# A 16-channel block-circulant mixing done on 32 rows in four row groups, with a transposed output and the plain operand in fp32

## The chip, the cores and the metric

One core of a Trainium2 chip runs the kernel; the metric is device microseconds of one execution, the median of three runs. Engines are named as the profile names them: PE (TensorE; PEld its weight loads), DVE (VectorE), ACT (ScalarE), POOL (GpSimd), SP (which issues the transfers). DMA queues move data between DRAM and SBUF; matmul results land in PSUM banks of 128 × 512 fp32 words.

## The reference

The input x is 16 images of 16 channels of 512 × 512 fp32. Two residual layers follow one another:

```python
# layer 0: a 3x3 convolution whose kernel is mixed per image from 3 experts
x = x + conv3x3_reflect(groupnorm8(x), softmax(mean(groupnorm8(x)) @ fc_w.T + fc_b) . w_experts) + bias
# layer 1: a complex 3x3 convolution over the spectrum
X = rfftn(groupnorm8(x), axes=(-2, -1))
Yr = conv(Xr, wr) - conv(Xi, wi) + b_real
Yi = conv(Xr, wi) + conv(Xi, wr) + b_imag
x = x + irfftn(Yr + 1j * Yi, axes=(-2, -1))
```

A convolution over the spectrum is, in the image, a product with a smooth function of the row and column: three functions per axis (1, a cosine, a sine). So layer 1 becomes, for each image row, a mixing of the 16 channels with weights that depend on the row, applied to three products of x (the plain one, by a cosine of the column, by a sine of the column), and a correction for the spectrum's edge.

## The kernel before

An image stays in SBUF as 64 strips of 8 rows: 128 partitions (16 channels, and 8 rows of each) by 512 columns, stored as even and odd parts of the left and right half (2 × 2 × 128). At the start, in a prologue, the kernel builds one set of mixing weights per strip: 6 matrices of 128 × 128 (three kinds of product, and two partners: the same column and the mirrored one), each as a half-precision high part and a low part, and stores them to DRAM. `strip_weights` (L682 to L688) computes them on DVE, ACT rounds the high part (L524), POOL subtracts for the low part (L315), SP stores (L217); DVE takes the statistics of image 0 in the same loop (L693).

Then a loop over 16 images: routing (softmax, small matmuls), the convolution of the 64 strips on PE in fp32 (L410, L411), a stretch between the stages for statistics, edge rows and bias, and the mixing of the 64 strips. The program is written by hand engine by engine; each engine runs its own list in order and waits on semaphores. The change is in the mixing, whose turn for strip k is, by engine:

- PE: `beta` (L485): 36 half-precision matmuls of 128 × 128 × 128, x stationary, weights moving, so the output has columns on the partitions (transposed); three pairs of halves (high-high, high-low, low-high) for each of the three products and four column quarters. Then 9 half-precision matmuls with the weights stationary and 512 columns moving (L492), then 4 fp32 matmuls (L499, 2 passes each) that turn beta's copy back, mirrored, into the same bank, and one for the edge row (L502). The last counts `y_done`.
- ACT: the high half of the plain operand for strip k+1 (`x_high`, L577), beta's copy from PSUM (L613), the high halves of the two products (L581, L583), the normalised x of strip k+2 (L570, L571), the copy of the finished output out of PSUM (L622, L624).
- DVE: the low halves (L898 for the plain operand, L903 and L905 for the products; the last counts `x_ready`, on which the next strip's `beta` waits), `unfold` of strip k−1 (L715 to L720), the statistics of the next image (L693), the products for strip k+2 (L888 to L894).
- SP: the load of a strip's weights (416 KB, two slots), the store of a finished strip, the load of the next image's strip (L282, L271, L289).

Matrices of a strip mix channels of one row only, so with 128 partitions of (channel, row) they hold a few nonzero places spread over all 128 rows.

Of the kernel before, what the change touches and what calls it, by code (L numbers as in the profile page):

```python
# [29 lines left out]
P = 128  # L30
C = 16
# [13 lines left out]
WJ = 6 * P + P // 2  # L45
# [9 lines left out]
g1_nps g1_norm bias_added bterm_mm g1_fh g1_fl g1_fm waits_passed consts_loaded em_copied bases_built wj_built  # L55
left_edges edges_ready conv_done half_ready fold_done acc_zeroed rows_summed rows_kept sel4_built accc_done accs_done sq_done s_done sj_kept
stats_read x0f_ready x0h_ready xcf_ready xsf_ready xch_ready xsh_ready x_ready beta_done bt_ready y_done
# [8 lines left out]
def emit(nc, x, e_main, e_halo, bias, fcw, fcb, d_all, gf_raw, em, frow, trig, hmat, hmat16, modt, gavg, ghalo, ident, sel,  # L66
# [3 lines left out]
    with ExitStack() as ctx:  # L70
# [6 lines left out]
        for name in SEMS:  # L77
# [4 lines left out]
        w_loaded = [sem(f"w_loaded{i}") for i in range(2)]  # L82
# [14 lines left out]
        g1m = sb("g1m", [P, P])  # L97
        ghm = sb("ghm", [P, 96])
# [11 lines left out]
        wring = sb("wring", [P, 2, 7, P])  # L110
        wflat = wring[:].rearrange("k v t n -> k v (t n)")
        w16 = wring[:].bitcast(F16).rearrange("k v t (h n) -> k v t h n", h=2)
# [4 lines left out]
        bfull = hflat[:, 0:2 * W].rearrange("k (v a b c) -> k v a b c", v=2, a=2, b=2)  # L117
# [30 lines left out]
        bases = x1[:, 0:5].rearrange("k a b c d -> k (a b c d)")[:, 0:18 * P].rearrange(  # L148
            "k (u t n) -> k u t n", u=3, t=6)
        dall = x1[:, 5:10].rearrange("k a b c d -> k (a b c d)")[:, 0:18 * P].rearrange(  # L150
            "k (r a e n) -> k r a e n", r=2, a=3, e=3)

        wf = x1[:, 10:14].rearrange("k a b c d -> k (a b c d)")[:, 0:12 * P].rearrange(
            "k (v t n) -> k v t n", v=2, t=6)

        bdiag, brow = x1[0:32, 14, 0, 0], x1[0:32, 15]

# [4 lines left out]
        MXL, RS48, SH48 = 34, 44, 45  # L162
# [4 lines left out]
        def ps(name):  # L167
            return ctx.enter_context(nc.psum_tensor(name, [P, W], F32))
        cps = [ps(f"cps{i}") for i in range(4)]
# [7 lines left out]
        o5 = out.rearrange("b c (j d) n -> b j c d n", d=D)  # L177

        const_dmas = [
            (emain[:], e_main), (biast[:], bias), (fcwt[:], fcw), (fcbt[:], fcb),  # L180
            (dall, d_all), (djt[:, :, :, 0], d_all[:, :, :, 0]), (djt[:, :, :, 1], d_all[:, :, :, 2]),
            (gfr[:], gf_raw), (fsel[:], fselt), (bdiag, brow_w), (brow, frow), (tr[:], trig), (hm[:], hmat), (h16[:], hmat16), (mod[:], modt), (g1m[:], gavg),
# [23 lines left out]
        def _(sp):  # L206
            for dst, src in const_dmas:
                sp.dma_start(dst, src).then_inc(s["consts_loaded"], 16)
# [27 lines left out]
            def image(b, more):  # L236
# [57 lines left out]
                if more:  # L294
                    load_first(b + 1)
# [776 lines left out]
```

## Time and profile before

| | us |
|---|---|
| median of 3 runs (10125.1, 10138.18, 10134.15) | 10134.15 |
| the profiled execution | 10121.0 |
| its span | 10119.2 |
| PE busy | 9686.3 (96%) |
| DVE busy | 8955.0 (88%) |
| ACT busy | 5707.6 (56%) |
| POOL busy | 462.3 (5%) |
| granted clock, mean | 0.985 |

The page's shares are means over all stages. A stage is read by itself from a table of stretches: busy time of each engine in that stretch, the count of instructions, the clock that PE was granted (1.00 is 2.4 GHz, 0.50 is 1.2 GHz) and the share of the DMA queues. In a timeline, each row has the start and the duration in us, the engine, the line of the kernel, the operation and its tiles; records of one line that follow one another are drawn together with their count (x36). The start of the next row of the engine, not the end of this one, tells how long the engine was held, since instructions overlap at their ends.

### The profile page before, as it was taken

The numbers are of one execution on the slowest core, as the hardware profiler recorded it, in microseconds if no ns is written. First come the engines' busy times: TensorE is split into PE (matmuls) and PEld (weight loads), VectorE is DVE, ScalarE is ACT, GpSimd is POOL, SyncE is SP. The second block draws the span as 40 slices with busy tenths as digits, with TensorE's granted clock in tenths as the row PEclk, the third lists the DMA queues.
The fourth block names the chain that finished last, engine by engine and source line by source line (L and its number), as shares of the span: only waits on it lengthen the run. The fifth ranks groups of instructions, "written<-read, shape, count | busy, mean of one in ns | idle before, by whom it ended". The sixth has DMA issues, their size and how long they took to land.

```text
span 10119.2 us, 246631 instructions
## 1 busy us (share of the span) xinstructions
PE 9686.3 (96%) x67970; PEld 5875.5 (58%) x67970; DVE 8955.0 (88%) x26325; ACT 5707.6 (56%) x14658; POOL 462.3 (5%) x1637
## 2 busy tenths in 40 slices
PE   0899999999999999999999999999999999999999
PEld 0365574755647466474655747556475664746557
DVE  8898898988989898898988989889898888989888
ACT  1365573755647466474655737556374664746557
POOL 4100000000000000000000000000000000000000
PEclk9999999999999999999999999999999999999999
DMA  5455464554646445464554645545364454645534
GB/s 173 125 152 152 127 179 117 162 145 134 171 110 182 137 143 161 118 182 128 150 153 126 180 118 163 146 134 171 108 181 137 142 162 116 181 130 149 156 109 134
DMA packets 758897, 1477.93 MB, mean 146 GB/s; under 512 B 124928, under 2 KB 127152, under 8 KB 758528
## 3 DMA queue, kind: packets, MB, share of 16 engines
q1 hardware_dynamic: 758656, 1474.66, 51.5%
q8 instruction: 158, 2.59, 0.1%
q14 instruction: 83, 0.68, 0.0%
HBM read 1180.59 MB, written 295.70 MB: 146 GB/s over the span
## 4 chain that ended last, share of the span: by engine, by line
PE 44%; DVE 38%; issue 13%; DVEq 1%; POOL 1%; DMA 1%; ACT 1%; SPq 0%; ACTq 0%; POOLq 0%
PE cps L410 26%; PE cps L411 9%; DVE xparts L905 6%; DVE yp L715 6%; DVE bst L693 5%; DVE acc L888 3%; DVE acc L889 3%; DVE acc L894 3%; DVE acc L893 3%; PE pj L396 3%; DVE xparts L903 2%; DVE halo L720 2%; PE cps L485 2%; DVE halo L719 1%; PE cps L492 1%
## 5 line engine op out<-in xcount | busy, mean ns | idle before, releaser
L410 PE MATMUL cps<-xs,wc 128*128 128x512 f32 x6144 | 2833.0, 596 | 15.9 <-POOL halo L335 15.5
L485 PEld LDWEIGHTS cps<-wring,xparts 128*128 128x128 f16 x36864 | 2087.1, 98 | 363.8 <-issue 213.3
L485 PE MATMUL cps<-wring,xparts 128*128 128x128 f16 x36864 | 2251.0, 220 | 43.1 <-DVE xparts L905 9.8
L492 PE MATMUL cps<-xparts,wring 128*128 128x512 f16 x9216 | 2156.2, 379 | 0.0
L410 PEld LDWEIGHTS cps<-xs,wc 128*128 128x128 f32 x6144 | 1138.6, 189 | 1585.2 <-issue 1584.5
L549 ACT ACTIVATE yp<-cps 128x256 f32<-128x256 f32 x1024 | 648.8, 634 | 2387.2 <-PE cps L411 2387.2
L492 PEld LDWEIGHTS cps<-xparts,wring 128*128 128x128 f16 x9216 | 858.9, 98 | 845.7
L570 ACT ACTIVATE acc<-x,sm 128x256 f32 (+1 forms) x1024 | 615.2, 601 | 1274.5 <-DVE xparts L905 1274.5
L499 PEld LDWEIGHTS cps<-hm,halo 128*128 128x128 f32 x8192 | 1075.5, 192 | 147.3
L499 PE MATMUL cps<-hm,halo 128*128 128x128 f32 x8192 | 1079.5, 275 | 0.0
L411 PE MATMUL cps<-halo,wh 96*128 96x512 f32 x2048 | 1047.4, 592 | 0.0
L788 DVE SCALAR_TENSOR_TENSOR x<-cps,sm,yp 128x256 f32 x1024 | 495.6, 484 | 558.6 <-ACT yp L549 424.3
L804 DVE SCALAR_TENSOR_TENSOR junk<-x,tr 128x128 bf16<-128x128 f32 x4096 | 945.3, 287 | 0.0
L794 DVE SCALAR_TENSOR_TENSOR acc<-x,mod,acc 128x512 f32<-128x512 f32 x1024 | 770.2, 752 | 135.8
L797 DVE SCALAR_TENSOR_TENSOR acc<-x,mod,acc 128x512 f32<-128x512 f32 x1024 | 763.9, 746 | 0.0
L903 DVE TENSOR_TENSOR xparts<-acc,xparts 128x512 f16<-128x512 f32 x1024 | 701.9, 685 | 35.9 <-ACT xparts L581 35.0
L715 DVE TENSOR_TENSOR yp<-yp,x 128x512 f32<-128x512 f32 x1024 | 701.5, 685 | 3.6 <-ACT yp L624 3.6
L693 DVE BATCH_NORM_STATS2 bst<-xs 128x512 f32 (+1 forms) x1024 | 703.1, 687 | 0.0
L905 DVE TENSOR_TENSOR xparts<-acc,xparts 128x512 f16<-128x512 f32 x1024 | 701.3, 685 | 0.0
L898 DVE TENSOR_TENSOR xparts<-acc,xparts 128x512 f16<-128x512 f32 x1024 | 701.1, 685 | 0.0
L411 PEld LDWEIGHTS cps<-halo,wh 96*128 96x128 f32 x2048 | 389.5, 190 | 491.6 <-issue 491.6
L622 ACT ACTIVATE yp<-cps,bj 128x128 f32<-128x128 f32 x2048 | 617.0, 350 | 60.3 <-PE cps L502 60.3
(180 smaller groups left out, 11179.0 us busy)
## 6 DMA issues: line engine op xcount, KB each, us to landing
xs<-in_x SPq DMA_DIRECT2D x2048, 256.0 KB, 3.5
wring<-wj_scratch SPq DMA_DIRECT2D x1024, 416.0 KB, 3.1
out<-halo SPq DMA_DIRECT2D x1024, 256.0 KB, 2.9
halo<-in_x SPq DMA_DIRECT2D x3072, 64.0 KB, 2.6
wj_scratch<-wring SPq DMA_DIRECT2D x64, 384.0 KB, 2.3
wj_scratch<-in_em SPq DMA_DIRECT2D x1, 2048.0 KB, 10.7
x<-in_d_all SPq DMA_DIRECT2D x1, 1152.0 KB, 6.2
djt<-in_d_all SPq DMA_DIRECT2D x2, 384.0 KB, 7.2
```

The costliest lines, as they stand in the source:

```text
L410: nc.tensor.matmul(cps[u][:], wc[:, t], xs[:, u // 2, u % 2, t:t + W], start=t == 0, stop=False)
L411: nc.tensor.matmul(cps[u][:], wh[:], halo[0:96, u // 2, u % 2, 2:2 + W], start=False, stop=True).then_inc(s["conv_done"], 1)
L485: last = nc.tensor.matmul(cps[v][:, (2 * sg + p) * P:(2 * sg + p + 1) * P], x16[:, v, t, hs, sg, p], w16[:, v, 3 + t, hmv], start=(n, t) = ...
L492: nc.tensor.matmul(cps[2 + v][:], w16[:, v, t, hs], x16[:, v, t, hmv].rearrange("k a b c -> k (a b c)"), start=(n, t) == (0, 0), stop=False)
L499: nc.tensor.matmul(cps[2 + v][:, o:o + P], bfull[:, v, sg, p], hm[:, sg, p], start=False, stop=False)
L693: nc.vector.bn_stats(bst[:, i], xs[:, v, w, 1:1 + W]).then_inc(s["stats_read"], 1)
L715: tt(yp[:, v], yp[:, v], x1[:, i], ALU.add).then_inc(s["yr_ready"], 1)
L794: stt(acc[:, 1], xf, mod[:, 0, bass.ds(i, 1)], acc[:, 1], ALU.mult, ALU.add).then_inc(s["accc_done"], 1)
L797: stt(acc[:, 2], xf, mod[:, 1, bass.ds(i, 1)], acc[:, 2], ALU.mult, ALU.add).then_inc(s["accs_done"], 1)
L804: last = stt(junk2[:, 2 * t + p], x1[:, i, 1, p], 1.0, tr[:, t, p], ALU.mult, ALU.mult, accum_out=sjt[:, 2 * t + p, u:u + 1])
L903: tt(x16[:, v, 1, 1], xf[:, 1], x16[:, v, 1, 0], ALU.subtract)
L905: tt(x16[:, v, 2, 1], xf[:, 2], x16[:, v, 2, 0], ALU.subtract).then_inc(s["x_ready"], 1)
```

## The change

The order of a strip's 128 partitions becomes (row, channel): the convolution's weights and a number of constants are rearranged by DVE at the start, so that the convolution delivers this order, and the output is stored from it. Two rows of 16 channels are then 32 neighbouring partitions, and a strip's mixing matrix falls into four blocks of 32 × 32; both partners stand side by side, so a block's moving operand is 64 columns wide. The weights of a strip shrink to 32 columns each (192 words per strip instead of 768; 128 KB with the edge row, four slots).

In the mixing, `columns(k)` runs for each of four column quarters and four row groups of 32 partitions: one fp32 matmul (plain product, with x and weights in fp32, 2 passes) and six half-precision matmuls (two products, three pairs of halves). x is stationary (32 rows, 128 columns), the output is transposed and lies in four PSUM banks, one for each row group. ACT copies all of it (128 × 1024 words) to SBUF as `tcols`. `rows_back(k)` turns it back: four fp32 matmuls with an identity for the same column, four with the mirror, and the edge row; it stands one strip later in PE's list. `x_high`, its low half and beta's copy are gone; `unfold` lags by two strips, the output's copy by one.

In PE's list of one mixing turn, before (names: `cps0` to `cps3` the PSUM banks, `wring` the strip's weights, `xparts` the operands, `halo` beta's copy, `hm` the mirror):

```order
L485 MATMUL cps1<-wring,xparts 128x128 [waits w_loaded1,x_ready]
L485 MATMUL cps1<-wring,xparts 128x128 x35
L492 MATMUL cps3<-xparts,wring 128x512 [waits yp_ready]
L492 MATMUL cps3<-xparts,wring 128x512 x8
L499 MATMUL cps3<-hm,halo 128x128 [waits bt_ready]
L499 MATMUL cps3<-hm,halo 128x128 x3
L502 MATMUL cps3<-f16,wring 128x512 [waits f_ready]
```

This is one strip whole. After, the end of one strip's `columns` (whose quarter of 4 and 24 matmuls stands four times in a turn), `rows_back`, and the start of the next strip's `columns` (`tps` the four banks of the columns, `tcols` their copy, `pj` and `pbf` the output banks, `idm` the identity):

```order
L508 MATMUL tps<-wring,xparts 128x64 x4
L515 MATMUL tps<-wring,xparts 128x64 x24
L527 MATMUL pj<-idm,tcols 128x128 [waits yp_ready,t_copied]
L527 MATMUL pj<-idm,tcols 128x128 x3
L531 MATMUL pj<-hm,tcols 128x128 x4
L534 MATMUL pj<-f16,wring 128x512 [waits f_ready]
L508 MATMUL tps<-wring,xparts 128x64 [waits t_copied,w_loaded3,x_ready]
L508 MATMUL tps<-wring,xparts 128x64 x3
L515 MATMUL tps<-wring,xparts 128x64 x24
```

The 36 matmuls over 128 rows and the 9 wide ones have become 112 over 32 rows. The copy on which L527 waits is that of the strip before.

In ACT's list of one mixing turn, before (`acc` the products, `yp` the output):

```order
L577 ACTIVATE xparts<-acc 128x512 [waits x0f_ready,y_done]
L613 ACTIVATE halo<-cps1 128x512 [waits beta_done]
L581 ACTIVATE xparts<-acc 128x512 [waits xcf_ready]
L583 ACTIVATE xparts<-acc 128x512 [waits xsf_ready]
L570 ACTIVATE acc<-x1,sm 128x256 [waits x_ready]
L571 ACTIVATE acc<-x1,sm 128x256
L622 ACTIVATE yp<-cps3,bj 128x128 [waits y_out_ready,y_done]
L622 ACTIVATE yp<-cps3,bj 128x128
L624 ACTIVATE yp<-cps3 128x256
L577 ACTIVATE xparts<-acc 128x512 [waits x0f_ready,y_done]
```

The high halves of the products stand behind beta's copy here, which waits for L485 alone. After:

```order
L661 ACTIVATE tcols<-tps 128x4x8x32 [waits y_done,t_done]
L620 ACTIVATE xparts<-acc 128x512 [waits xcf_ready,t_done]
L622 ACTIVATE xparts<-acc 128x512 [waits xsf_ready]
L613 ACTIVATE xparts<-x1,sm 128x256 [waits x_ready,t_done]
L614 ACTIVATE xparts<-x1,sm 128x256
L646 REGISTER_ALU [waits y_done]
L648 ACTIVATE yp<-pj,bj 128x128 [waits y_out_ready]
L648 ACTIVATE yp<-pj,bj 128x128
L650 ACTIVATE yp<-pj 128x256
L661 ACTIVATE tcols<-tps 128x4x8x32 [waits y_done,t_done]
```

The copy out of PSUM (L661) has moved ahead of both products' high halves and waits for all of `columns`; L577 is gone, and the output's copies (L648, L650) are those of the strip before.

```diff
--- before.py
+++ after.py
-WJ = 6 * P + P // 2
+NW = 4 * C
+WJ = 3 * NW + P // 2
...
+        xn = xparts[:, :, 0].rearrange("k v (a b c) -> k v a b c", a=2, b=2)
+        wring = sb("wring", [P, UN, WJ])
+        whalf = wring[:].bitcast(F16)
+        wplain = wring[:, :, 0:NW]
+        w16 = whalf[:, :, 2 * NW:6 * NW].rearrange("k v (t h a n) -> k v t h a n", t=2, h=2, a=2)
+        wmix = whalf[:, :, 2 * NW:6 * NW].rearrange("k v (t h n) -> k v t h n", t=2, h=2)
+        wedge = whalf[:, :, 6 * NW:6 * NW + P]
+        tcols = sb("tcols", [P, 2, 8, P])
...
-        bfull = hflat[:, 0:2 * W].rearrange("k (v a b c) -> k v a b c", v=2, a=2, b=2)
...
+        tps = ctx.enter_context(nc.psum_tensor("tps", [P, 4 * W], F32))
+        cps = [tps[:, W * i:W * (i + 1)] for i in range(4)]
...
+        ybank = (pbf, pj)
...
+        o5 = out.rearrange("b c (j d) n -> b j d c n", d=D)
...
+                        sp.dma_start(wring[:, u], scratch[i]).then_inc(w_loaded[u], 16)
+
+                        if not (isinstance(it, int) and it == 0):
+                            store(b, i - 4, u % 2)
...
+                    nc.gpsimd.tensor_copy(wedge[:, v].rearrange("k (d o) -> k d o", d=D),
+                                          emall[:, it * UN + u].rearrange("k (o d) -> k d o", d=D))
+                    nc.gpsimd.tensor_tensor(w16[:, v, :, 1], wf[:, v].rearrange("k (a t) n -> k t a n", a=2)[:, 1:3],
+                                            w16[:, v, :, 0], ALU.subtract).then_inc(s["wj_built"], 1)
...
+                def columns(k, u, count):
+
+                    v = u % 2
+                    pe.wait_ge(s["x_ready"], k + 2)
+                    pe.wait_ge(w_loaded[u], count)
+                    pe.wait_ge(s["t_copied"], k + 1)
+                    for sg in range(2):
+                        for p in range(2):
+                            for q in range(4):
+                                rows = slice(32 * q, 32 * q + 32)
+                                o = W * q + 4 * C * (2 * sg + p)
+                                nc.tensor.matmul(tps[:, o:o + 4 * C], xn[rows, v, sg, p], wplain[rows, u],
+                                                 start=True, stop=False)
+                            for t in range(2):
+                                for n, (hs, hmv) in enumerate(PAIRS):
+                                    for q in range(4):
+                                        rows = slice(32 * q, 32 * q + 32)
+                                        o = W * q + 4 * C * (2 * sg + p)
+                                        last = nc.tensor.matmul(tps[:, o:o + 4 * C], x16[rows, v, 1 + t, hs, sg, p],
+                                                                wmix[rows, u, t, hmv], start=False,
+                                                                stop=(t, n) == (1, 2))
+                    last.then_inc(s["t_done"], 1)
...
+                def rows_back(k, u):
+
+                    v = u % 2
+                    yb = ybank[v]
+                    pe.wait_ge(s["t_copied"], k + 2)
+                    pe.wait_ge(s["yp_ready"], k + 1)
+                    for m in range(4):
+                        nc.tensor.matmul(yb[:, m * P:(m + 1) * P], tcols[:, v, 2 * m], idm[:], start=m == 0, stop=False)
+                    for sg in range(2):
+                        for p in range(2):
+                            o = (2 * sg + 1 - p) * P
+                            nc.tensor.matmul(yb[:, o:o + P], tcols[:, v, 2 * (2 * sg + p) + 1], hm[:, sg, p],
+                                             start=False, stop=False)
+                    pe.wait_ge(s["f_ready"], b + 2)
+                    nc.tensor.matmul(yb[:], wedge[:, u], f16[:].rearrange("k a b c -> k (a b c)"), start=False,
+                                     stop=True).then_inc(s["y_done"], 1)
...
+                        columns(k, u, (b * IT + it + 1) * 16)
+                        if not (isinstance(it, int) and it == 0 and u == 0):
+                            rows_back(k - 1, (u - 1) % UN)
+                turns(pe, mix_turn, peel_first=True)
+                rows_back(b * NS + NS - 1, UN - 1)
...
+                    wkinds = wf[:, u % 2].rearrange("k (a t) n -> k t a n", a=2)
+                    nc.scalar.activation(wplain[:, u % 2].rearrange("k (a n) -> k a n", a=2), wkinds[:, 0], ACT.Copy)
+                    nc.scalar.activation(w16[:, u % 2, :, 0], wkinds[:, 1:3], ACT.Copy).then_inc(s["wh_ready"], 1)
...
-                def normalise(k, i):
-                    act.wait_ge(s["x_ready"], k + 1)
-                    nc.scalar.activation(xf[:, 0, 0], x1[:, i, 0], ACT.Identity, scale=col(RSX), bias=col(NB1))
-                    nc.scalar.activation(xf[:, 0, 1], x1[:, i, 1], ACT.Copy, scale=col(RSX)).then_inc(
+                def normalise(k, i, v):
+                    act.wait_ge(s["t_done"], k + 1)
+                    act.wait_ge(s["x_ready"], k)
+                    nc.scalar.activation(xn[:, v, 0], x1[:, i, 0], ACT.Identity, scale=col(RSX), bias=col(NB1))
+                    nc.scalar.activation(xn[:, v, 1], x1[:, i, 1], ACT.Copy, scale=col(RSX)).then_inc(
...
-                def x_high(k, v):
-                    act.wait_ge(s["y_done"], k + 1)
-                    act.wait_ge(s["x0f_ready"], k + 1)
-                    nc.scalar.activation(x16[:, v, 0, 0], xf[:, 0], ACT.Copy).then_inc(s["x0h_ready"], 1)
...
-                        if not (last and u == UN - 1):
-                            x_high(k + 1, 1 - v)
-                        act.wait_ge(s["beta_done"], k + 1)
-                        nc.scalar.activation(bfull[:, v].rearrange("k a b c -> k (a b c)"), cps[v][:],
-                                             ACT.Copy).then_inc(s["bt_ready"], 1)
+                        act.wait_ge(s["t_done"], k + 3)
+                        act.wait_ge(s["y_done"], k + 3)
+                        nc.scalar.activation(tcols[:, v].rearrange("k m (q n) -> k q m n", q=4),
+                                             tps[:].rearrange("k (q m n) -> k q m n", q=4, n=2 * C)[:, :, 0:8],
+                                             ACT.Copy).then_inc(s["t_copied"], 1)
                         if not (last and u == UN - 1):
                             products_high(k + 1, 1 - v)
                         if not (last and u >= UN - 2):
-                            normalise(k + 2, i + 2)
-                        act.wait_ge(s["y_done"], k + 3)
-                        act.wait_ge(s["y_out_ready"], k + 1)
-                        for p in range(2):
-                            nc.scalar.activation(yp[:, v, 0, p], cps[2 + v][:, p * P:(p + 1) * P], ACT.Identity,
-                                                 scale=1.0 / SY, bias=bj[:, p, bass.ds(i, 1)])
-                        nc.scalar.activation(yp[:, v, 1].rearrange("k a b -> k (a b)"), cps[2 + v][:, HW2:W], ACT.Copy,
-                                             scale=1.0 / SY).then_inc(s["yp_ready"], 1)
-                turns(act, mix_turn, peel_last=True)
+                            normalise(k + 2, i + 2, v)
+                        if not (isinstance(it, int) and it == 0 and u == 0):
+                            keep_output(k - 1, i - 1, 1 - v)
+                turns(act, mix_turn, peel_first=True, peel_last=True)
+                keep_output(b * NS + NS - 1, NS - 1, 1)
...
+                    unfold(n * NS - NS - 2, NS - 2, 0, (n * (NS // 2) - NS // 2) * 16)
...
-                def x_low(k, v):
-                    dve.wait_ge(s["x0h_ready"], k + 1)
-                    tt(x16[:, v, 0, 1], xf[:, 0], x16[:, v, 0, 0], ALU.subtract)
...
                         if not (last and u == UN - 1):
-                            x_low(k + 1, 1 - v)
-                        if not (last and u == UN - 1):
                             products_low(k + 1, 1 - v)
-                        if not (first and u == 0):
-                            unfold(k - 1, i - 1, 1 - v, (b * (NS // 2) + it * 2 + (u - 1) // 2 + 1) * 16)
+                        if not (first and u < 2):
+                            unfold(k - 2, i - 2, v, (b * (NS // 2) + it * 2 + (u - 2) // 2 + 1) * 16)
                         if more:
                             stats(i, u // 2, u % 2, 2 * b * IT + 2 * IT + it + 1)
```

## Rows read from the trace of the kernel before

**Rows 1.** Table of stretches: prologue, one mixing, the last mixing.

```profile
core 0: us, PE busy (x) PEld busy (x) DVE busy (x) ACT busy (x) POOL busy (x), PEclk, DMA share, GB/s
0.00:282.40 282.40, 2.07 (x2) 0.49 (x2) 252.75 (x261) 57.10 (x67) 130.09 (x70) 1.00 0.53 170
1172.40:1508.60 336.20, 333.34 (x3458) 250.12 (x3455) 323.94 (x694) 249.40 (x570) 0.00 (x0) 0.99 0.61 176
9794.00:10113.40 319.40, 319.38 (x3407) 249.66 (x3406) 286.86 (x624) 245.43 (x562) 0.00 (x0) 1.00 0.45 134
```

**Rows 2.** Edge row matmul L502, 1176 to 1509 us: min/median/max ns, first and last start.

```profile
L502 PE MATMUL cps<-f,wring x64: 379/379/379, 1179.1 to 1508.2; 128*128 128x512 f16 x64
```

**Rows 3.** The same line in the last image.

```profile
L502 PE MATMUL cps<-f,wring x63: 379/379/379, 9799.3 to 10113.0; 128*128 128x512 f16 x63
```

**Rows 4.** Timeline of VectorE, one strip: start, duration, line, tiles.

```profile
7504.35 0.69 DVE L898 TENSOR_TENSOR xparts<-acc,xparts 128x512 f16<-128x512 f32 x1
...
7505.55 0.69 DVE L905 TENSOR_TENSOR xparts<-acc,xparts 128x512 f16<-128x512 f32 x1
7506.15 0.69 DVE L715 TENSOR_TENSOR yp<-yp,x 128x512 f32<-128x512 f32 x1
...
7507.66 0.69 DVE L693 BATCH_NORM_STATS2 bst<-xs 128x512 f32 x1
7508.27 0.41 DVE L888 TENSOR_TENSOR acc<-acc,tr 128x256 f32<-128x256 f32 x1
...
7509.60 0.68 DVE L898 TENSOR_TENSOR xparts<-acc,xparts 128x512 f16<-128x512 f32 x1
```

**Rows 5.** Timeline of the prologue, line L688.

```profile
99.65 2.17 DVE L688 SCALAR_TENSOR_TENSOR x<-x,mod 128x768 f32<-128x768 f32 x1
...
103.48 2.17 DVE L688 SCALAR_TENSOR_TENSOR x<-x,mod 128x768 f32<-128x768 f32 x1
```

**Rows 6.** Timeline of ScalarE, the same strip.

```profile
7507.78 0.38 ACT L624 ACTIVATE yp<-cps 128x256 f32<-128x256 f32 x1
...
7508.59 0.60 ACT L613 ACTIVATE halo<-cps 128x512 f32<-128x512 f32 x1
7509.09 0.62 ACT L581 ACTIVATE xparts<-acc 128x512 f16<-128x512 f32 x1
7509.72 0.63 ACT L583 ACTIVATE xparts<-acc 128x512 f16<-128x512 f32 x1
```

**Rows 7.** Timeline of TensorE, the same strip.

```profile
7504.96 1.05 PE L499 MATMUL cps<-hm,halo 128*128 128x128 f32 x8
7505.85 0.38 PE L502 MATMUL cps<-f,wring 128*128 128x512 f16 x1
7506.38 2.18 PE L485 MATMUL cps<-wring,xparts 128*128 128x128 f16 x36
7508.39 2.10 PE L492 MATMUL cps<-xparts,wring 128*128 128x512 f16 x9
```

**Rows 8.** Timeline of TensorE between convolution and mixing, narrow fp32 passes.

```profile
1150.49 1.06 PE L396 MATMUL pj<-x,selm 128*32 128x512 f32 x8
1151.49 1.06 PE L420 MATMUL pf<-acc,selm 128*48 128x512 f32 x2
...
1157.46 0.43 PE L433 MATMUL pstat<-sm,selm 128*48 128x1 f32 x6
1157.75 0.23 PE L434 MATMUL pstat<-sm,selm 128*48 128x1 f32 x2
...
1158.78 2.86 PE L443 MATMUL pj<-xparts,djt 128*128 128x64 f32 x24
```

**Rows 9.** Table of stretches around the clock's change, and the first L485.

```profile
1158.00:1166.00 8.00, 7.67 (x61) 6.83 (x61) 6.61 (x29) 3.50 (x8) 1.27 (x1) 1.00 0.00 0
1166.00:1176.30 10.30, 10.30 (x51) 7.02 (x50) 4.98 (x13) 3.63 (x9) 0.00 (x0) 0.50 0.01 2
1176.30:1200.00 23.70, 23.68 (x239) 17.56 (x237) 21.17 (x45) 17.27 (x40) 0.00 (x0) 1.00 0.51 149
...
1172.42 4.00 PE L485 MATMUL cps<-wring,xparts 128*128 128x128 f16 x36
```

More of the change, by code:

```diff
@@ L81, in emit @@
         halo_loaded = [sem(f"halo_loaded{i}") for i in range(2)]
-        w_loaded = [sem(f"w_loaded{i}") for i in range(2)]
+        w_loaded = [sem(f"w_loaded{i}") for i in range(UN)]
         w_stored = [sem(f"w_stored{i}") for i in range(2)]
@@ L281, in mix_turn @@
                         sp.wait_ge(s["y_done"], b * NS + i + 1)
-                        sp.dma_start(wflat[:, u % 2, 0:WJ], scratch[i]).then_inc(w_loaded[u % 2], 16)
-                        if not (isinstance(it, int) and it == 0 and u < 3):
-                            store(b, i - 3, (u + 1) % 2)
+                        sp.dma_start(wring[:, u], scratch[i]).then_inc(w_loaded[u], 16)
+                        if not (isinstance(it, int) and it == 0):
+                            store(b, i - 4, u % 2)
                         if more:
@@ L359, in _ @@
             pe.wait_ge(s["consts_loaded"], CONSTS)
-            nc.tensor.matmul(pf[:], bdiag, brow.rearrange("k a b c -> k (a b c)"), start=True, stop=True).then_inc(
+            pe.wait_ge(s["orders_built"], 1)
+            nc.tensor.matmul(pf[:], border, brow.rearrange("k a b c -> k (a b c)"), start=True, stop=True).then_inc(
                 s["bterm_mm"], 1)
             pe.sem_inc(s["conv_done"], 4)
-            pe.sem_inc(s["y_done"], 2)
+            pe.sem_inc(s["y_done"], 4)
+            pe.sem_inc(s["t_done"], 2)
             def keep_warm(n):
@@ L374, in image @@
                 nc.tensor.matmul(pstat[:, 0:1], g1m[:], col(MV0), start=True, stop=True)
+                nc.tensor.matmul(pstat[:, 9:10], g1x[:], col(MV0), start=True, stop=True)
                 nc.tensor.matmul(pstat[0:96, 1:2], ghm[:], col(MV0), start=True, stop=True).then_inc(s["g0_mean"], 1)
@@ L425, in image @@
                 pe.wait_ge(s["g1_m1"], b + 1)
-                nc.tensor.matmul(pstat[:, 16:18], g1m[:], sm[:, M1:M1 + 2], start=True, stop=True).then_inc(s["g1_ps"], 1)
+                nc.tensor.matmul(pstat[:, 16:18], g1n[:], sm[:, M1:M1 + 2], start=True, stop=True).then_inc(s["g1_ps"], 1)
                 pe.wait_ge(s["accs_done"], b * NS + NS + 1)
@@ L602, in image, with keep_output @@
                 act.wait_ge(s["g1_bj"], b + 1)
+                def keep_output(k, i, v):
+                    yb = ybank[v]
+                    act.wait_ge(s["y_done"], k + 5)
+                    act.wait_ge(s["y_out_ready"], k + 1)
+                    for p in range(2):
+                        nc.scalar.activation(yp[:, v, 0, p], yb[:, p * P:(p + 1) * P], ACT.Identity,
+                                             scale=1.0 / SY, bias=bj[:, p, bass.ds(i, 1)])
+                    nc.scalar.activation(yp[:, v, 1].rearrange("k a b -> k (a b)"), yb[:, HW2:W], ACT.Copy,
+                                         scale=1.0 / SY).then_inc(s["yp_ready"], 1)
                 def mix_turn(it):
-                    last = isinstance(it, int)
+                    last = isinstance(it, int) and it == IT - 1
                     for u in range(UN):
```

159 lines of the change are left out of this document (79 added, 80 removed).

## The prediction

> **What bounds the kernel now.** I read first the table of stretches [rows 1]. The prologue (0 to 282.4 us) keeps VectorE busy for 252.75 of 282.40 us and TensorE for 2.07, so building the strip weights is VectorE's. In the mixing of one image (1172.4 to 1508.6) TensorE is busy for 333.34 and VectorE for 323.94 of 336.20 us: two engines are full together. In the last image's mixing, where no statistics of a next image are taken, TensorE stays full (319.38 of 319.40) and VectorE falls to 286.86. The edge row matmul comes once per strip, so it gives the period: (1508.2 − 1179.1)/63 = 5.22 us in an ordinary image, (10113.0 − 9799.3)/62 = 5.06 in the last [rows 2, 3]. The first is VectorE's own queue: the x_low of one strip starts at 7504.35 and the next at 7509.60, with nothing idle between [rows 4]. The second is TensorE's sum. With 960 strips in the fifteen ordinary images, 0.1 us per strip is 96 us; that is the term to get right.
>
> **What the change removes.** Prologue: the weights built per strip shrink from 768 to 192 words. VectorE now starts one strip's second product every 103.48 − 99.65 = 3.83 us [rows 5]. Of that, the two products take some 3.2, and the statistics' 0.6 stay. A quarter of 3.2 is 0.8, so the queue alone would need 1.4; but the two products, ScalarE's two copies, POOL's copy and subtraction and the store form a chain over two buffers, with the waits between engines unchanged in number. I take 2.1 per strip (bounds 1.4 and 3.0). In front of the loop stand some 20 new VectorE copies that reorder constants, and the edge table is loaded before the loop: estimated 8 us. Term: 64 × (3.83 − 2.1) − 8 = **−103 us** (−148 to −45).
>
> Mixing, VectorE: x_low (L898) goes. It and the two products_low take 7506.15 − 7504.35 = 1.80 us, 0.60 each; the unfold takes 1.51, the statistics 0.61, the products 1.33 [rows 4]. So VectorE's queue falls from 5.25 to **4.65** per strip, the new floor; 4.77 with the hand-over between ScalarE's second half and the subtraction showing.
>
> Mixing, ScalarE: x_high and the 512-wide copy of beta go, a copy of 1,024 PSUM columns comes. Its price is not in the trace; the 128x512 copy's next instruction starts 0.50 later, the 128x256 one takes 0.38 [rows 6], so 1,024 columns take 0.96 (bounds 0.9 and 1.2). ScalarE's total stays near 3.8 per strip and doesn't bound.
>
> Mixing, TensorE: before, a turn is L485's 36, L492's 9, the 8 passes of L499 and L502: 5.06. After, `columns` is 16 fp32 and 96 half-precision matmuls on 32 rows each, 64 columns streamed: with two passes for fp32, 128 pairs of a load and a pass. `rows_back` is 8 fp32 matmuls of 128 columns (16 passes) and the edge row. L499's 8 passes take 7505.85 − 7504.96 = 0.89 to the next line's start [rows 7], and the edge row, 512 columns at L492's rate, 2.10/9 = 0.23; so rows_back takes 2 × 0.89 + 0.23 = **2.0**. That is known; `columns` is not. A whole-array fp32 pass takes 0.11 at 128 columns (0.89/8) and hardly another time at 64: L443's 24 take 2.86 with the last one's drain [rows 7, 8]. If the four row groups run beside one another, the fp32 part is 8 such steps (four places × two passes) of 0.112: 0.90. Each half-precision step of four row groups costs between 0.028 (half of L485's 0.056 for 128 columns, 2.01/36 from its start to L492's [rows 7]) and the whole 0.056; 24 steps: 0.67 to 1.34. With a tail of 0.2 for the last result, T = 1.77 to 2.44 us. That groups can run beside one another is seen in L396, four groups of 32 columns: its eight 512-column fp32 passes take 1.06 together, and L420's two, with 48 columns each, take 1.06 as well [rows 8]. That is of column groups, not of rows, and I choose T = **1.9**, nearer the low end.
>
> TensorE alone would then need 3.9, so it no longer bounds. What is late next is a **ring** over three engines, which the order shows: ScalarE's copy of the columns stands ahead of products_high of the next strip, VectorE subtracts after that, and TensorE's next columns wait for these halves. Before, beta and the 9 wide matmuls kept TensorE busy meanwhile (2.10, 0.89 and 0.23 us); now rows_back covers only 2.0 us. One trip round: T, hand-over 0.03 (L485 ends at 7508.56, L613 starts at 7508.59 [rows 6, 7]), copy 0.96, first half 0.63 [rows 6], hand-over 0.08 (the mean of the two others), first subtraction 0.60, second 0.69 [rows 4], hand-over to TensorE 0.13 (7506.24 to 7506.38 [rows 4, 7]): T + 3.12 = **5.02 us** against 5.22, and above VectorE's 4.65 to 4.77. TensorE idles some 1.1 us per strip. Term: 960 × 0.20 = **−200 us**; by the bounds of T, 4.89 to 5.56 per strip: −320 to +325. Last image: 64 × 0.04 = −3.
>
> Added per image: the pipeline is one step deeper, so at its start and end a strip's rows_back (2.0), the output's three ScalarE instructions and a second unfold (1.51) stand uncovered, partly beside one another: **+4 us**, 16 times: +64 (bounds 0 and, for a whole extra turn, +80). The convolution's instructions are the same in number and shape: nothing. The weights' load falls by two thirds and was hidden anyway: nothing; if the ring shortens, 4 slots in place of 2 cover it.
>
> **Sum.** 10121.0 (the profiled execution; 13 below the median shown) − 103 − 200 − 3 + 64 = 9879; with the 13 us, 9,892. Written by the ring's length L, in this frame: total = 4,750 + 1,024 × L, and no change is at L = 5.26, so T = 2.14.
>
> **A rule that speaks against it.** L433's six one-column passes take 0.29 until L434 starts, 0.049 each [rows 8], so a pass is not free however little it streams. The Trainium skill, "TensorEngine Tiling (Array Packing)", Instruction Overhead, says that each matmul costs some 60 cycles, that one column is no quicker than 60, and that tiling should not be taken out of a dimension that is already small. By that rule, an estimate from its figure at 2.4 GHz, 128 passes take 3.2 us, the ring 6.3, and the kernel about 11,200 us. The row's 0.049 agrees in kind and is longer than these 60 cycles (0.025 us); it is of fp32 passes over the whole array, and no row here shows small half-precision passes. By the rule, rival 2 comes true, at its milder price.
>
> **Rivals.**
> 1. *The ring eats the gain.* T is 2.15 to 2.35 (half-precision steps at the whole 0.056), or the hand-overs cost 0.1 more each. For it: nothing in the trace shows loads at half price. L = 5.2 to 5.4: 10,075 to 10,280, about the time before.
> 2. *The four row groups don't overlap* (this ends slower). Each of 128 passes takes its own turn at the front of TensorE. With the tail of 0.2, 0.015 each gives T = 2.1 and loses nothing, and it decides from there up: at L485's half, 0.028, T = 3.8, L = 6.9, 11,800; at L433's 0.049, T = 6.5, L = 9.6, 14,600. For it: L433. Against: L396. The part of it that says the change doesn't do what it says: groups share one queue.
> 3. *The clock doesn't stay up.* Ahead of the mixing the granted clock is 1.00 from 1158 to 1166 us, 0.50 from there to 1176.3, and 1.00 after it [rows 9]: 2.4, 1.2 and again 2.4 GHz. It fell after 8 us in which TensorE was busy for 7.67, but with short passes (L443's 64 columns among them), and rose within the first strip of 128-row work; L485's 36 took 4.00 there in place of 2.18 [rows 7, 9]. After the change, a turn has 2.0 us of full work, short passes on 32 rows and 1.1 us idle. Against: the convolution and the mixing so far hold 1.00. At the low clock TensorE's turn is 1.84 × 3.9 = 7.2, all strips: 12,100; a third of them: 10,630.
> 4. *The longer loop body* (112 short matmuls per strip) has its instructions fetched late. No row prices it; an assumed 0.6 per strip is 10,500. Against: the loop before shows no such wait; its body was smaller.
>
> **How the numbers follow.** Forecast 0.55 (9,640 to 10,075), rival 1 0.17, rival 2 0.13, rival 3 0.10, rival 4 0.05. I forecast the likeliest, 9,890. The low end 9,650 is VectorE's floor of 4.77; the high end 10,800 takes in rival 1, 4, a partial clock loss and the mild end of rival 2, and leaves out some 0.15 above and 0.03 below; the forecast's own range is 9,640 to 10,075. A change under 0.2% (20 us) can't be told from none here. Faster: 0.55 and a third of rival 1, 0.60; same: 0.05; slower: the rest, 0.35.
>
> **What would show it.** Right: the prologue ends near 180 us; the edge row matmul's period is 4.85 to 5.15 us; TensorE idle about 1 us per strip ahead of the first columns, released by the last subtraction; VectorE over 90% busy; granted clock 1.00; the columns span 1.75 to 2.2 us. Wrong: columns over 2.2 us (rival 1 or 2, by their spacing), granted clock under 0.95 in the mixing (rival 3), idle time on TensorE within the columns that nothing releases (rival 4). If VectorE has no idle time at a period near 4.7, the ring was too pessimistic.

## The result: 10,014 us against 10,130, and the profile after

The changed kernel takes 10,014.3 us (10,012.0 to 10,016.3 in 4 runs) against 10,129.7 (4 runs) of the kernel before: ratio 0.9884, interval 0.9869 to 0.9900. It is faster, as forecast, but by 115 us (1.2%) instead of 240; the time lies within the range of 9,650 to 10,800. The profiled execution spans 10,014.1 us against 10,119.2.

First the page and, of the mixing of one image and of the last, the table of stretches (columns as in [rows 1]):

```profile
PE 8753.9 (87%) x161186; PEld 5804.4 (58%) x161186; DVE 8281.7 (83%) x25336; ACT 5476.4 (55%) x13698; POOL 394.9 (4%) x1701
...
L508 PE MATMUL tps<-wring,xparts 32*128 32x64 f32 x32768 | 1888.9, 294 | 930.0 <-DVE xparts L971 930.0
...
L661 ACT ACTIVATE tcols<-tps 128x1024 f32<-128x1024 f32 x1024 | 1049.5, 1025 | 1437.1 <-PE tps L515 1437.1
...
L969 DVE TENSOR_TENSOR xparts<-acc,xparts 128x512 f16<-128x512 f32 x1024 | 709.1, 692 | 537.0 <-ACT xparts L620 537.0
```

```profile
0.00:188.90 188.90, 2.07 (x3) 0.52 (x3) 117.14 (x281) 32.30 (x131) 53.65 (x134) 1.00 0.61 162
464.90:794.50 329.60, 271.24 (x9281) 243.56 (x9280) 290.80 (x628) 237.23 (x508) 0.00 (x0) 0.99 0.47 121
9676.40:10006.70 330.30, 272.10 (x9280) 244.38 (x9280) 252.20 (x565) 237.21 (x507) 0.00 (x0) 0.98 0.30 73
```

Against [rows 1] no engine is full in the mixing now: TensorE is busy for 271 of 330 us, VectorE for 291. The page says who waits for whom, and it is a circle: the first columns (L508) for VectorE's last subtraction, 930 us in all; the copy (L661) for the last columns; the first subtraction (L969) for ScalarE's high half. The edge row's starts give the period; it alternates between two banks, so this is every second strip:

```profile
L534 PE MATMUL pj<-f,wring x31: 379/379/379, 491.7 to 794.1; 128*128 128x512 f16 x31
...
L534 PE MATMUL pj<-f,wring x32: 379/379/379, 9693.7 to 10006.3; 128*128 128x512 f16 x32
```

(794.1 − 491.7)/60 = 5.04 us, and (10006.3 − 9693.7)/62 = 5.04 in the last image, against 5.22 and 5.06 [rows 2, 3]. That the two are equal now, though the last image takes no statistics on VectorE (0.61 us per strip [rows 4]), already says that VectorE's queue does not set the period. One trip round the ring, from the timelines:

```profile
477.51 0.45 PE L508 MATMUL tps<-wring,xparts 32*128 32x64 f32 x8
...
479.43 1.16 PE L527 MATMUL pj<-idm,tcols 128*128 128x128 f32 x8
...
482.55 0.45 PE L508 MATMUL tps<-wring,xparts 32*128 32x64 f32 x8 [0.86 <-DVE xparts L971]
...
479.56 1.02 ACT L661 ACTIVATE tcols<-tps 128x1024 f32<-128x1024 f32 x1 [1.05 <-PE tps L515]
480.48 0.62 ACT L620 ACTIVATE xparts<-acc 128x512 f16<-128x512 f32 x1
...
481.21 0.69 DVE L969 TENSOR_TENSOR xparts<-acc,xparts 128x512 f16<-128x512 f32 x1 [2.21 <-ACT xparts L620]
481.81 0.68 DVE L971 TENSOR_TENSOR xparts<-acc,xparts 128x512 f16<-128x512 f32 x1
```

Columns 477.51 to 479.43, 1.92 us (forecast 1.9); to the copy 0.13; copy 0.92; high half and hand-over 0.73; first subtraction 0.60; second and hand-over 0.74: 5.04 us, where 5.02 was forecast. TensorE's idle time, 0.86 us, is the rest beside rows_back.

So where did the missing 125 us go? The profiled spans differ by 105 us where the prediction's sum has 242, so in this frame 137 us are to be found. The profiled span by stages (starts of the first routing matmul, of the first convolution matmul, of L485 or L508, of the edge rows; the means are over images 0 to 14, for routing 1 to 15):

| | before | after | difference |
|---|---|---|---|
| prologue, to the first routing matmul | 284.4 | 188.9 | −95.5 |
| an image, routing to routing (mean of 15) | 615.2 | 613.7 | −1.45 × 15 = −21.8 |
| of that: 63 periods | 63 × 5.225 | 63 × 5.031 | −12.2 |
| of that: first columns or beta to first edge row | 5.9 | 12.9 | +7.1 |
| of that: routing, to the convolution | 14.3 | 17.5 | +3.2 |
| of that: convolution, to the first columns or beta | 263.8 | 264.6 | +0.8 |
| the last image to the end | 607.4 | 619.5 | +12.1 |

The mixing's steady state won what was forecast, and each image gave ten of its twelve microseconds back at its two ends. The first is at the start of the mixing:

```profile
467.17 0.40 PE L515 MATMUL tps<-wring,xparts 32*128 32x64 f16 x24
470.66 0.71 PE L508 MATMUL tps<-wring,xparts 32*128 32x64 f32 x8 [3.08 <-DVE xparts L971]
...
474.01 2.08 PE L527 MATMUL pbf<-idm,tcols 128*128 128x128 f32 x8
...
477.51 0.45 PE L508 MATMUL tps<-wring,xparts 32*128 32x64 f32 x8
```

```profile
457.50:464.90 7.40, 7.40 (x19) 3.59 (x19) 3.19 (x10) 1.30 (x3) 0.00 (x0) 0.50 0.01 2
464.90:467.60 2.70, 2.68 (x129) 2.55 (x128) 1.03 (x2) 1.53 (x4) 0.00 (x0) 0.70 0.00 0
467.60:470.70 3.10, 0.04 (x4) 0.04 (x4) 2.20 (x5) 2.95 (x5) 0.00 (x0) 0.88 0.00 0
470.70:474.00 3.30, 3.30 (x128) 3.22 (x128) 1.84 (x5) 0.00 (x0) 0.00 (x0) 0.50 0.02 5
474.00:477.50 3.50, 3.50 (x25) 3.17 (x17) 1.73 (x3) 2.95 (x5) 0.00 (x0) 0.61 0.02 5
```

After strip 0's columns there is no rows_back yet to do. TensorE stands idle for 3.08 us, the granted clock then is 0.50 (1.2 GHz), and strip 1's columns take 3.35 us instead of 1.92, rows_back of strip 0 3.50 instead of 2.0. The wait and the two slow pieces are 3.1 + 1.4 + 1.5 = 6.0 of the 7.1 us. In this image, and in three more, the clock rose during strip 0's columns and fell again in the wait; in the other 12 of the 16 images it is 0.50 from ahead of the mixing on and does not rise before the wait. In all 16 it is back at 1.00 only 11.6 to 14.3 us after the first columns, where before it was so 0.8 to 3.9 us after the first L485.

The second is in the routing. TensorE, of the kernel before and then of the changed one:

```profile
901.15 0.59 PE L381 MATMUL pstat<-fcwt,pmb 128*128 128x3 f32 x2 [2.52 <-DVE pmb L748]
...
907.24 2.53 PE L368 MATMUL pbf<-h 128*128 128x512 f16 x11
910.29 2.84 PE L410 MATMUL cps<-xs,wc 128*128 128x512 f32 x6 [0.52 <-POOL halo L335]
```

```profile
802.14 0.58 PE L402 MATMUL pstat<-fcwt,pmb 128*128 128x3 f32 x2 [3.92 <-DVE pmb L816]
802.59 4.43 PE L388 MATMUL pbf<-h 128*128 128x512 f16 x10
807.11 1.44 PE L408 MATMUL pstat<-sm,wc 128*128 128x1 f32 x6
...
808.84 4.85 PE L388 MATMUL pbf<-h 128*128 128x512 f16 x11
```

The second unfold stands between the variance and the broadcast (`pmb`) that TensorE waits for, and the wait grows from 2.52 to 3.92 us, by that unfold's 1.4. Behind it the eleven filler matmuls (which nobody reads) take 4.85 us, at the low clock, where they took 2.53 before. In eight images the low clock reaches into the convolution, whose first 6 us have a granted clock of 0.72 to 0.76 there (before, 0.89 at the least); from its first to its last matmul these images take 239.0 to 239.6 us, the others 237.4 to 238.5. That is most of the table's +0.8.

### The profile page after: what moved, and what is told of

It reads as the page before. It is cut to its first block, busy times and chain, and to the rows that moved or that the text cites. A ratio compares the mean times of both kernels' runs of the same rounds, so it can differ in the third digit from the quotient of the medians.

```text
span 10014.1 us, 436345 instructions
## 1 busy us (share of the span) xinstructions
PE 8753.9 (87%) x161186; PEld 5804.4 (58%) x161186; DVE 8281.7 (83%) x25336; ACT 5476.4 (55%) x13698; POOL 394.9 (4%) x1701
## 4 chain that ended last, share of the span: by engine, by line
PE 46%; DVE 28%; issue 13%; ACT 7%; DVEq 2%; DMA 2%; SPq 1%; ACTq 0%; POOL 0%; POOLq 0%
PE tps L432 27%; PE tps L433 9%; DVE yp L781 6%; ACT xparts L620 6%; DVE xparts L969 5%; DVE bst L759 5%; DVE acc L959 3%; DVE acc L958 3%; PE pj L418 3%; PE tps L508 2%; DVE xparts L971 2%; DVE halo L786 2%; PE tps L515 1%; DVE halo L785 1%; PE pf L486 1%
## 5 line engine op out<-in xcount | busy, mean ns | idle before, releaser
L432 PE MATMUL tps<-xs,wc 128*128 128x512 f32 x6144 | 2846.7, 599 | 27.0 <-POOL halo L353 27.0
L508 PE MATMUL tps<-wring,xparts 32*128 32x64 f32 x32768 | 1888.9, 294 | 930.0 <-DVE xparts L971 930.0
L508 PEld LDWEIGHTS tps<-wring,xparts 32*128 32x128 f32 x32768 | 1530.4, 187 | 1318.9 <-DVE xparts L971 965.8
L432 PEld LDWEIGHTS tps<-xs,wc 128*128 128x128 f32 x6144 | 1142.7, 189 | 1601.4 <-issue 1601.3
L661 ACT ACTIVATE tcols<-tps 128x1024 f32<-128x1024 f32 x1024 | 1049.5, 1025 | 1437.1 <-PE tps L515 1437.1
L515 PE MATMUL tps<-wring,xparts 32*128 32x64 f16 x98304 | 1682.1, 190 | 0.0
L515 PEld LDWEIGHTS tps<-wring,xparts 32*128 32x128 f16 x98304 | 1638.3, 103 | 0.1
L969 DVE TENSOR_TENSOR xparts<-acc,xparts 128x512 f16<-128x512 f32 x1024 | 709.1, 692 | 537.0 <-ACT xparts L620 537.0
L433 PE MATMUL tps<-halo,wh 96*128 96x512 f32 x2048 | 1048.2, 592 | 0.0
L971 DVE TENSOR_TENSOR xparts<-acc,xparts 128x512 f16<-128x512 f32 x1024 | 700.7, 684 | 0.0
L620 ACT ACTIVATE xparts<-acc 128x512 f16<-128x512 f32 x1024 | 636.8, 622 | 0.0
L622 ACT ACTIVATE xparts<-acc 128x512 f16<-128x512 f32 x1024 | 633.8, 619 | 0.0
L527 PE MATMUL pbf<-idm,tcols 128*128 128x128 f32 x4096 | 607.7, 293 | 0.0
```

Of the source, the lines that this page charges most:

```text
L432: nc.tensor.matmul(cps[u], wc[:, t], xs[:, u // 2, u % 2, t:t + W], start=t == 0, stop=False)
L433: nc.tensor.matmul(cps[u], wh[:], halo[0:96, u // 2, u % 2, 2:2 + W], start=False, stop=True).then_inc(s["conv_done"], 1)
L508: nc.tensor.matmul(tps[:, o:o + 4 * C], xn[rows, v, sg, p], wplain[rows, u], start=True, stop=False)
L515: last = nc.tensor.matmul(tps[:, o:o + 4 * C], x16[rows, v, 1 + t, hs, sg, p], wmix[rows, u, t, hmv], start=False, stop=(t, n) == (1, 2))
L620: nc.scalar.activation(x16[:, v, 1, 0], xf[:, 1], ACT.Copy).then_inc(s["xch_ready"], 1)
L661: nc.scalar.activation(tcols[:, v].rearrange("k m (q n) -> k q m n", q=4), tps[:].rearrange("k (q m n) -> k q m n", q=4, n=2 * C)[:, :, 0: ...
```

## The experiments

The theory: A, the period is the ring of columns, copy, high half and subtractions, and the gain is lost at the two ends, by a wait and by the low clock that goes with it. The rivals are named with each run. Ratios are to the kernel before (10,122 to 10,130 us in these comparisons); the changed kernel's is 0.9884. The ratios of runs 2, 3 and 4 lie 0.002 below it, and their intervals overlap with its own (0.9869 to 0.9900), so what these three show is read from their traces.

**1. The ring cut.** In ScalarE's turn the high halves go ahead of the copy:

```diff
+                        if not (last and u == UN - 1):
+                            products_high(k + 1, 1 - v)
                         act.wait_ge(s["t_done"], k + 3)
                         act.wait_ge(s["y_done"], k + 3)
                         nc.scalar.activation(tcols[:, v]...
-                        if not (last and u == UN - 1):
-                            products_high(k + 1, 1 - v)
```

> In ScalarE's turn the high halves of the next strip's products stand ahead of the copy of the columns; nothing else changes. Theory A (the period of 5.03 us is the ring of columns, copy, first high half, two subtractions): the halves no longer wait for the copy, so the ring is cut and VectorE's own 4.65 to 4.8 us is the next limit; 1,024 strips times 0.23 to 0.38 and 1 to 3 us per image at the first strip give 9,570 to 9,770 us against 10,014. Rival B (the period is set by something else: TensorE's own work with its loads, or transfers): within 20 us of 10,014.

Measured: 9,703.8 us (9,702.2 to 9,708.3), ratio 0.9586 (0.9570 to 0.9602), 310 us below the changed kernel. The same engines do the same work, in another order on one of them, so rival B falls. Of the 313 us by which its span is shorter, some 287 lie in the periods and 27 ahead of the first edge rows. The edge row's starts, in one image and in the last:

```profile
L534 PE MATMUL pj<-f,wring x31: 379/379/380, 1085.2 to 1371.7; 128*128 128x512 f16 x31
...
L534 PE MATMUL pj<-f,wring x32: 379/379/379, 9432.3 to 9693.9; 128*128 128x512 f16 x32
```

The period is (1371.7 − 1085.2)/60 = 4.78 us, and (9693.9 − 9432.3)/62 = 4.22 in the last image. Now the statistics' 0.6 us make a difference: VectorE has become the limit, and its timeline of one strip shows it but for 0.16 us:

```profile
3602.11 0.69 DVE L969 TENSOR_TENSOR xparts<-acc,xparts 128x512 f16<-128x512 f32 x1 [0.16 <-ACT xparts L620]
3602.72 0.69 DVE L971 TENSOR_TENSOR xparts<-acc,xparts 128x512 f16<-128x512 f32 x1
...
3606.89 0.69 DVE L969 TENSOR_TENSOR xparts<-acc,xparts 128x512 f16<-128x512 f32 x1 [0.16 <-ACT xparts L620]
```

**2. Strip 1's halves earlier.** Only the first strips of each image are touched:

```diff
                 normalise(b * NS + 1, 1, 1)
+                products_high(b * NS + 1, 1)
                 act.wait_ge(s["g1_frows"], b + 1)
...
                 sin_product(b * NS + 1, 1)
+                products_low(b * NS + 1, 1)
                 dve.wait_ge(s["g1_fl"], n)
```

> Only the halves of strip 1 of each image are made earlier: the high halves ahead of ScalarE's edge rows, the low halves ahead of VectorE's; the turns of the loop stay. Theory A (of the 7.0 us that the edge row's first start is late by, 2 to 3 are TensorE's wait of 3.1 us for strip 1's operands, and 1.4 and 1.5 the low clock in that strip's columns and rows_back): 16 times 2 to 5 us, 9,935 to 9,980 us. Rival B (the 7 us are only the strip by which the pipeline is deeper): 10,014 within 15 us.

Measured: 9,983.8 us (9,982.6 to 9,989.3), ratio 0.9862 (0.9846 to 0.9879): 30 us below the changed kernel, 4 short of the expectation's weaker end. The wait goes from 3.1 to 1.2 us, but strip 1's columns still run at the low clock:

```profile
1074.70:1078.00 3.30, 3.30 (x129) 3.27 (x128) 1.53 (x3) 1.53 (x4) 0.00 (x0) 0.50 0.00 0
1078.00:1079.40 1.40, 0.19 (x17) 0.06 (x5) 0.92 (x2) 1.20 (x2) 0.00 (x0) 0.50 0.00 0
1079.40:1082.70 3.30, 3.30 (x128) 3.23 (x128) 1.43 (x4) 0.71 (x2) 0.00 (x0) 0.50 0.02 5
```

In 13 of the 16 images, this one among them, the clock is low ahead of the wait already; in the three in which it had risen it fell all the same. So a shorter wait alone does not keep the clock. The first edge row comes 2.0 us earlier per image (10.96 us after the first columns, 12.93 in the changed kernel), but the 63 periods behind it are 0.9 us longer, with more of the low clock among them (61 us in all 16 images, 7 in the changed kernel). The mixing as a whole is 1.1 us shorter, 17 of the 30 us; the rest lies mainly in the convolution and the routing, which this run leaves as they were. So the wait's 1.9 us are not all won in the total.

**3. The wait filled.** `keep_warm(13)` between `columns` of strip 0 and of strip 1.

> 13 half-precision matmuls of 512 columns that nobody reads, into a free bank, once per image between the columns of strip 0 and those of strip 1, where TensorE waits 3.1 us for operands. The wait stays. Theory A (the low clock there costs 1.4 us in the columns of strip 1 and 1.5 in rows_back of strip 0): at the high clock the 13 take 2.8 us and fit the wait, 16 times 1.5 to 2.9 us are won, 9,967 to 9,990 us. Rival B (the clock makes no difference there, since the ring waits for ScalarE and VectorE): 10,014 or later.

Measured: 9,984.6 us (9,982.7 to 9,991.4), ratio 0.9864 (0.9847 to 0.9880), 30 us below the changed kernel. In this image the wait for operands is about the same; the clock is not:

```profile
1075.70:1078.40 2.70, 2.70 (x129) 2.63 (x128) 0.93 (x2) 1.53 (x4) 0.00 (x0) 0.67 0.00 0
1078.40:1081.60 3.20, 3.03 (x27) 1.19 (x13) 2.26 (x5) 2.94 (x5) 0.00 (x0) 1.00 0.03 5
1081.60:1083.50 1.90, 1.90 (x128) 1.87 (x128) 1.88 (x5) 0.00 (x0) 0.00 (x0) 1.00 0.00 0
```

Strip 1's columns take 1.9 us here, and in every image, against 3.36 in the changed kernel, and the first edge row comes 2.1 us earlier per image: the clock's part is shown. How it compares with the wait's is not. In the 10 images in which the clock rises only within the filler, the filler outlasts the wait (3.4 to 5.0 us), and the mixing as a whole is 0.9 us shorter per image; the rest of the 30 us lies, as in run 2, where nothing was changed.

**4. The second unfold earlier.**

```diff
                 nc.vector.bn_aggr(...).then_inc(s["g0_aggr"], 1)
+                if finish:
+                    unfold(n * NS - NS - 2, NS - 2, 0, (n * (NS // 2) - NS // 2) * 16)
                 dve.wait_ge(s["g0_mean"], n)
...
                 if finish:
-                    unfold(n * NS - NS - 2, NS - 2, 0, (n * (NS // 2) - NS // 2) * 16)
                     unfold(n * NS - NS - 1, NS - 1, 1, (n * (NS // 2) - NS // 2) * 16)
```

> Of the two unfolds that stand in the routing, that of strip 62 is moved ahead, behind the aggregation of the statistics, where VectorE waits 2.26 us for TensorE. Theory A (routing is 3.3 us longer than before because of the second unfold's 1.45 us, and because TensorE's wait, longer by it, leaves the clock low until the convolution): 15 times 1.5 to 3.3 us, 9,964 to 9,992 us. Rival B (the longer routing comes from the new wait ahead of the filler matmuls or from the new constants): 10,014 within 10 us.

Measured: 9,980.9 us (9,971.1 to 9,995.3), ratio 0.9860 (0.9844 to 0.9877), 33 us below the changed kernel. The routing takes 15.4 us on average where the changed kernel takes 17.5 and the kernel before 14.3:

```profile
802.64 0.59 PE L402 MATMUL pstat<-fcwt,pmb 128*128 128x3 f32 x2 [2.41 <-DVE pmb L817]
...
808.52 2.53 PE L388 MATMUL pbf<-h 128*128 128x512 f16 x11
813.25 1.12 PE L432 MATMUL tps<-xs,wc 128*128 128x512 f32 x2 [2.19 <-POOL halo L353]
```

The wait is back at 2.41 us and the filler at 2.53. Not all of it is won: the convolution now waits 2.19 us for POOL's halo in this image, which was hidden by the low clock. The routing's 2.1 us per image are 31 us in 15 images.

**5. Group by group.** The same 128 passes, all 8 of one row group before the next group's (the loop over q goes outside those over t and the pairs).

> The same 128 passes of columns in another order: for each column quarter all 8 passes of one row group, then all of the next, so that neighbours in TensorE's list are nearly always of one group. Theory A (the 1.92 us of the columns come from four row groups that run beside one another, because neighbours in the list are of different groups): the passes follow one another, 32 of fp32 at 0.11 and 96 at 0.028 to 0.056, 6 to 9 us, period 9 to 12, 14,400 to 17,200 us. Rival B (a pass on 32 rows is cheap by itself, 1.92/128 = 0.015): columns stay under 2.2 us, 10,000 to 10,300 us.

Measured: one run, 17,761.7 us, above the expected interval. From the timeline of a strip where the clock is high; and from the table of stretches, part of a strip where it is low, and 300 us of the mixing:

```profile
708.92 0.27 PE L508 MATMUL tps<-wring,xparts 32*128 32x64 f32 x1
...
709.25 0.27 PE L508 MATMUL tps<-wring,xparts 32*128 32x64 f32 x1
```

```profile
700.00:703.90 3.90, 3.90 (x54) 3.83 (x51) 0.00 (x0) 0.00 (x0) 0.00 (x0) 0.50 0.00 0
...
700.00:1000.00 300.00, 300.00 (x3417) 284.47 (x3415) 108.26 (x236) 91.81 (x191) 0.00 (x0) 0.58 0.19 50
```

The 8 passes of one group and column quarter (two of fp32, of which the first is shown for two groups in a row, and six of half precision) take 0.33 us, so four groups take 1.3 us, where the changed kernel takes 1.92/4 = 0.48 for the same: the order that puts different groups next to one another is worth a factor of 2.8, and rival B falls. The order changes two things at once: neighbours in the list are then of one row group, and they also add into the same columns of one PSUM bank. Which of the two costs the factor, no run here separates. A strip's columns would be 16 × 0.33 = 5.3 us at the high clock, the ring 5.3 + 3.1 = 8.4, 3,440 us more in 1,024 strips. That is less than half of the 7,750 us measured; the rest goes with the clock, 0.58 in these stretches of the mixing: of the 1,008 periods, 429 run at 0.50 throughout and take 14.3 us each. The prediction's third rival is real for this order of the passes and not for the changed kernel's.

**6. The three moves together** (1, 2 and 4).

> The high halves ahead of the copy (first run), the halves of strip 1 made earlier (second) and the unfold of strip 62 behind the aggregation (fourth), together. Theory A (three separate places): 9,704 less the 33 us of the unfold, less the 1 us per image by which the second run starts its edge row earlier than the first, 9,640 to 9,680 us. Rival B (the start and the end of the mixing hide behind one another once the ring is cut): 9,690 to 9,710.

Measured: 9,660.3 us (9,655.4 to 9,672.6), ratio 0.9547 (0.9534 to 0.9560). This version beats both kernels, and it is 43 us below run 1, where the second and fourth moves won 30 and 33 by themselves. In the trace some 31 of the 43 are the routing (15.5 us per image, 17.5 in run 1); the first edge row comes 11.1 us after the first columns, 11.3 in run 1, so once the ring is cut, moving strip 1's halves adds little.

**7. With filler as well.** Six `keep_warm` matmuls between the columns of strips 0 and 1.

> The three moves together, and six half-precision matmuls that nobody reads between the columns of strip 0 and those of strip 1 of each image, where TensorE now waits 1.2 us for the copy. Theory A (what is left of the late start is the low clock in the columns of strip 1 and rows_back of strip 0, up to 2.9 us per image): the six take 1.3 us at the high clock and 2.6 at the low, 16 times 0 to 2.5 us are won, 9,620 to 9,660 us against 9,660. Rival B (at the low clock the filler only adds to the queue): 9,660 to 9,685.

Measured: 9,657.2 us (9,650.9 to 9,662.5), ratio 0.9538 (0.9525 to 0.9551). The runs overlap with those of the sixth; whether the filler helps here can't be told.

## Why the prediction came out as it did

**Right: the mechanism and its size.** The ring was forecast at T + 3.12 with T = 1.9, 5.02 us, and is 5.04. Run 1 bears it out: cut, the period falls to VectorE's queue at 4.78 (the forecast named 4.77 as that floor). Run 5 says nothing of the ring, since TensorE waits for operands for 49 us in that whole run and its own work sets the period. Of the signs that the prediction named, one did not come: VectorE is busy for 88% of the mixing, not over 90%.

**Right within its bounds: the prologue,** −95.5 against −103. One strip of it in the timeline:

```profile
92.77 0.42 DVE L751 SCALAR_TENSOR_TENSOR x<-x,mod 128x192 f32<-128x192 f32 x1 [0.65 <-POOL wring L333]
93.33 0.42 DVE L754 SCALAR_TENSOR_TENSOR x<-x,mod 128x192 f32<-128x192 f32 x1
...
95.20 0.42 DVE L754 SCALAR_TENSOR_TENSOR x<-x,mod 128x192 f32<-128x192 f32 x1
```

The second product comes every 2.0 us on average (2.1 was taken, 3.83 in [rows 5]), and VectorE waits for POOL in it: the chain between the engines, not the queue. From the first strip's second product to the last's the loop is 115 us shorter, where 111 were summed. The 8 us for what stands in front of the loop were worked out from no row, and they were too few: VectorE's first instruction waits for a load until 34.5 us (18.3 before), and the first strip's second product starts at 58.0 us instead of 35.7, 22 us later where 8 were summed. The loop and what follows it made up for half of the difference.

**The term that failed: "the pipeline is one step deeper ... partly beside one another: +4 us" per image.** It measured 7.1 + 3.2, some 10 us; with the end of the last image, this is 98 of the 137 us missing in the spans. The sum took it as work that stands uncovered (2.0 of rows_back, 1.5 of the unfold). What happened is two other things. At the start, the ring runs once with nothing beside it: strip 1's operands come 3.1 us after strip 0's columns. And the low clock lasted past each longer wait of TensorE: 2.9 us in the columns and rows_back at the start of the mixing, 2.3 in the filler of the routing. With the clock up, these pieces go back to 1.9 us (columns, run 3) and 2.53 (filler, run 4). What in the new order keeps the clock low so long, beside the wait, is not shown; it stays low in most images of run 2 with the wait cut to 1.2 us. The profile before had the sign of it: TensorE waits 2.5 us at the same place in the routing, and in [rows 9] the clock is low ahead of the mixing. The rivals put the low clock into the loop and not at its ends, where the waits are.

**The rest of the 137 us** is the 7.5 of the prologue, 14 of the convolution, which the prediction put at nothing ("the same in number and shape") and into which the low clock reaches, and the mixing itself: 15 × 12.2 + 2 = 185 us where 203 were summed. (960 × 0.20 is 192; the sum took 200.)

**Rival 2 and the rule behind it fell.** 128 passes take 1.92 us, 0.015 each. The Trainium skill, "TensorEngine Tiling (Array Packing)", Instruction Overhead, gives some 60 cycles to each matmul, which as an estimate at 2.4 GHz would have been 3.2 us (0.025 each): the measurement decides, and with passes of four row groups next to one another the rule does not hold here. In run 5, where neighbours share a group, a pass takes 0.33/8 = 0.041 us, longer than the rule's figure.

**Not seen: rivals 1 and 4, and 3 within the loop.** The ring's pieces came within 0.1 us of their costs each, and TensorE does not wait for instructions. Of some 1,000 turns 7 are longer than 5.3 us; the longest, 6.8 us from 5419.4, has a granted clock of 0.75.

## What to carry to other kernels

Write the chain of waits of one loop turn down as a ring, with the order on each engine, before the sum of each engine's work: here moving one engine's copy behind two of its other instructions was worth 310 us, nearly three times what the whole change had won. A pipeline that is made one step deeper is paid at the start and the end of every loop, and here the price was the wait plus what the clock did around it. A wait that was only shortened left the clock low (run 2); filler inside the wait brought it up, but took part of the gain itself (run 3).

## What the runs showed of the hardware

Four row groups of 32 partitions, each with its own stationary block and PSUM bank, run 2.8 times as fast when neighbours in TensorE's list are of different groups and banks (0.48 against 1.3 us for 32 passes), though the records of both orders show the engine as full. The starts of single half-precision passes say how: in the changed kernel those of four groups start at 477.779, 477.785, 477.792 and 477.799 us, and the next four from 477.807 on, a step every 0.029 us; in run 5, where one group's passes follow one another, they too come every 0.029 us (709.028, 709.056, 709.085). So four passes of different groups took the time of one. And one order of the same passes let the granted clock fall to 0.50 for whole strips (429 of 1,008) without any idle time, while the other held 1.00 in all but a few turns, with 0.86 us of idle time in every 5.04.
